# Four consecutive nodes per partition, whole adjacency rows, and a last turn finished tile by tile

## What was changed

Nodes are dealt to partitions four at a time: partition c of group g holds nodes 500g + 4c to 500g + 4c + 3, tile t taking the t-th of each. Loads of `x` and `h0` and stores of the output then move four consecutive 512-byte rows per partition as one run. The rows of an adjacency unit are four apart, and its transposing matmuls read both fp8 operands with a step of four elements where they read consecutive ones. From the fifth unit on an adjacency row is loaded in one piece. In the last turn the products of the last four pairs are kept back and then done for one tile after the other, and the closing work and stores go in three parts (tiles 0 and 1, tile 2, tile 3) instead of two.

```diff
-PITCH = N + 8
-CUT = 2 * 2 * GR + 4
+PITCH = N + 16
+CUT = 2 * 2 * GR + 16
...
-TAIL = (range(0, T - 1), range(T - 1, T))
+TAIL = (range(0, 2), range(2, 3), range(3, 4))
+HELD = 4
...
-        adj_in = [[sem(f"adj_in{i}_{j}") for j in range(2)] for i in range(SLOTS)]
+        adj_in = [sem(f"adj_in{i}") for i in range(SLOTS)]
+        adj_rest = [sem(f"adj_rest{u}") for u in range(FIRST)]
...
-        def tiles(src, g, n=T, lo=0, hi=P):
-
-            return bass.AP(tensor=src.tensor, offset=src.offset + (g * GR + lo) * F,
-                           ap=[[F, hi - lo], [RB * F, n], [1, F]])
+        def tiles(src, g, lo=0, hi=P, t=0, n=T):
+
+            return bass.AP(tensor=src.tensor, offset=src.offset + (g * GR + T * lo + t) * F,
+                           ap=[[T * F, hi - lo], [F, n], [1, F]])
...
             def load_tiles(dst, src, g, done):
 
-                if g < GROUPS - 1:
-                    sp.dma_start(dst, tiles(src, g)).then_inc(done, 16)
-                    return
-                sp.dma_start(dst[:, 0:T - 1], tiles(src, g, T - 1)).then_inc(done, 16)
-                last = bass.AP(tensor=src.tensor, offset=src.offset + (N - RB) * F, ap=[[F, RB], [1, F]])
-                sp.dma_start(dst[0:RB, T - 1], last).then_inc(done, 16)
+                hi = P if g < GROUPS - 1 else RB
+                sp.dma_start(dst[0:hi], tiles(src, g, 0, hi)).then_inc(done, 16)
...
-                    sp.wait_ge(out_ready, d + (len(TAIL) if d == GROUPS - 1 else 1))
                     g = (d + HALF) % GROUPS
-                    for lo, hi in ((0, WIDE), (WIDE, RB)):
-                        sp.dma_start(tiles(out, g, T, lo, hi), xs[lo:hi, g * T:(g + 1) * T, :]
-                                     ).then_inc(out_done, 16)
-            sp.wait_ge(out_done, 16 * 2 * GROUPS)
+                    for i, part in enumerate(TAIL if d == GROUPS - 1 else (range(T),)):
+                        sp.wait_ge(out_ready, d + i + 1)
+                        t, n = part[0], len(part)
+                        for lo, hi in ((0, WIDE), (WIDE, RB)):
+                            sp.dma_start(tiles(out, g, lo, hi, t, n), xs[lo:hi, g * T + t:g * T + t + n, :]
+                                         ).then_inc(out_done, 16)
+            sp.wait_ge(out_done, 16 * 2 * (GROUPS - 1 + len(TAIL)))
...
-            def load(u, piece):
-
-                if u >= SLOTS and piece == 0:
+            def load(u, c0=0, c1=N, rest=None):
+
+                if u >= SLOTS:
                     pool.wait_ge(blk_v, LAST[u - SLOTS] + 1)
-                c0, c1 = ((0, CUT), (CUT, N))[piece]
                 for lo, hi in ((0, WIDE), (WIDE, RB)):
-                    pool.dma_start(abuf[lo:hi, u % SLOTS, c0:c1], adj[u * RB + lo:u * RB + hi, c0:c1]
-                                   ).then_inc(adj_in[u % SLOTS][piece], 16)
+                    rows = bass.AP(tensor=adj.tensor, offset=adj.offset + (u // T * GR + T * lo + u % T) * N + c0,
+                                   ap=[[T * N, hi - lo], [1, c1 - c0]])
+                    pool.dma_start(abuf[lo:hi, u % SLOTS, c0:c1], rows
+                                   ).then_inc(adj_in[u % SLOTS] if rest is None else rest, 16)
 
             def add_parts(p):
 
                                         ).then_inc(summed_a, 1)
 
             pool.wait_ge(x_in[GROUPS - 3], 16)
-            for piece in range(2):
-                for u in range(FIRST):
-                    load(u, piece)
+            for u in range(FIRST):
+                load(u, 0, CUT)
+            for u in range(FIRST):
+                load(u, CUT, N, adj_rest[u])
             for u in range(FIRST, UNITS):
-                load(u, 0)
-                load(u, 1)
+                load(u)
                 if u % T == 0 and u // T >= 2:
                     add_parts(u // T - 2)
...
-                    pe.wait_ge(adj_in[u % SLOTS][0], 32 * (u // SLOTS + 1))
+                    pe.wait_ge(adj_in[u % SLOTS], 32 * (u // SLOTS + 1))
                     if t == 0:
                         pe.wait_ge(pick_in[g % 2], 16 * (g // 2 + 1))
-                if o == 2:
-                    pe.wait_ge(adj_in[u % SLOTS][1], 32 * (u // SLOTS + 1))
+                if o == 2 and u < FIRST:
+                    pe.wait_ge(adj_rest[u], 32)
                 set_free(("octet", s))
                 banks = banks_of(("octet", s))
                 for i in range(KS):
                     k = o * KS + i
-                    c = k // T * GR + k % T * RB
+                    c = k // T * GR + k % T
                     last = nc.tensor.matmul(banks[:, i // 4, i % 4 * RB:(i % 4 + 1) * RB],
-                                            abuf[:, u % SLOTS, c:c + P], pick[:, g % 2, t * RB:(t + 1) * RB],
+                                            abuf[:, u % SLOTS, c:c + T * P:T], pick[:, g % 2, t:GR:T],
                                             start=True, stop=True)
...
+            def products(p, t):
+
+                for j in range(2):
+                    k = 2 * p + j
+                    for m, src in enumerate((mpos, mneg)):
+                        last = nc.tensor.matmul(
+                            acc_b[:, t, m, :], src[:, p % 4, j * GW + t * RB:j * GW + t * RB + P],
+                            xm[:, k, m].rearrange("p h c -> p (h c)"),
+                            start=(k == 0), stop=(k == NT - 1))
+                return last
+
+            def turn(q, first=False, held=0):
+                for p in range(PAIRS - held):
                     if first and p % 2 == 0:
                         pe.wait_ge(xm_set, p // 2 + 1)
                     pe.wait_ge(mp_set, q * PAIRS + (p + 1))
                     for t in range(T):
                         if p == 0 and not first:
                             pe.wait_ge(evac, q * T + (t + 1 - T))
-                        for j in range(2):
-                            k = 2 * p + j
-                            for m, src in enumerate((mpos, mneg)):
-                                last = nc.tensor.matmul(
-                                    acc_b[:, t, m, :], src[:, p % 4, j * GW + t * RB:j * GW + t * RB + P],
-                                    xm[:, k, m].rearrange("p h c -> p (h c)"),
-                                    start=(k == 0), stop=(k == NT - 1))
+                        last = products(p, t)
                         if p == PAIRS - 1:
                             last.then_inc(tile_done, 1)
                     if p < PAIRS - 1:
                     else:
                         pe.wait_ge(tile_done, q * T + T)
                         pe.sem_inc(m_used, 1)
+                if held:
+                    pe.wait_ge(mp_set, q * PAIRS + PAIRS)
+                    pe.wait_ge(mn_set, q * PAIRS + PAIRS)
+                    for t in range(T):
+                        for p in range(PAIRS - held, PAIRS):
+                            last = products(p, t)
+                        last.then_inc(tile_done, 1)
 
             pe.wait_ge(none_left, 2)
             turn(0, first=True)
-            with pe.Fori(1, GROUPS) as q:
+            with pe.Fori(1, GROUPS - 1) as q:
                 turn(q)
+            turn(GROUPS - 1, held=HELD)
...
-            nc.scalar.activation(pick.rearrange("p s (t c) -> p (s t) c", t=T), diag.unsqueeze(1).to_broadcast([P, 2 * T, RB]),
-                                 ACT.Copy, saturate=False).then_inc(pick_set, 1)
+            for s in range(2):
+                nc.scalar.activation(pick[:, s].rearrange("p (c t) -> p c t", t=T),
+                                     diag.unsqueeze(2).to_broadcast([P, RB, T]),
+                                     ACT.Copy, saturate=False).then_inc(pick_set, 1)
...
-            evacuate(GROUPS - 1)
-            for i, tiles in enumerate(TAIL):
-                edgeless(GROUPS - 1, i, tiles)
-                divide(GROUPS - 1, i, tiles)
+            evacuate(GROUPS - 1, range(0, 3))
+            edgeless(GROUPS - 1, 0, TAIL[0])
+            divide(GROUPS - 1, 0, TAIL[0])
+            evacuate(GROUPS - 1, range(3, T))
+            edgeless(GROUPS - 1, 1, TAIL[1])
+            divide(GROUPS - 1, 1, TAIL[1])
+            edgeless(GROUPS - 1, 2, TAIL[2])
+            divide(GROUPS - 1, 2, TAIL[2])
...
+            def last_sums(i):
...
+            last_sums(0)
+            last_mean(0)
+            last_sums(1)
+            last_result(0)
+            last_mean(1)
+            last_sums(2)
+            last_result(1)
+            last_mean(2)
+            last_result(2)
```

More of the change, by code:

```diff
@@ L182, in graph_layers @@
         beyond = at(10360, SLOTS * PITCH // 4).rearrange("p (s c) -> p s c", s=SLOTS)[:, :, N // 4:PITCH // 4]
-        gbuf = at(16620, 1024, F8).rearrange("p (s k c) -> p s k c", s=4, k=KS)
-        gpad = at(16620, 1024, U8).rearrange("p (n c) -> p n c", c=P)[:, :, RB:P]
-        pick = at(17644, 250, F8).rearrange("p (s c) -> p s c", s=2)
+        gbuf = at(16632, 1024, F8).rearrange("p (s k c) -> p s k c", s=4, k=KS)
```

(38 more changed lines are left out.)

## The computation

```python
def reference(x, adj, h0, y, W, a1, a2):           # 5000 nodes, 128 features
    h = jnp.maximum(_layernorm(x), 0.0)
    A = adj * (y @ y.T)                             # edges within a class only
    A = A / jnp.maximum(jnp.sum(jnp.abs(A), axis=1, keepdims=True), 1e-12)
    x = x + 0.9 * (A @ h) + 0.1 * h0
    h = jnp.maximum(_layernorm(x), 0.0)
    Wh = h @ W
    e = jax.nn.leaky_relu(Wh @ a1 + (Wh @ a2).T, negative_slope=0.2)
    att = jax.nn.softmax(jnp.where(adj > 0, e, -9e15), axis=-1)
    return x + jax.nn.relu(att @ Wh)
```

## The kernel as it stood

| what | value |
|---|---|
| median of three runs | 746.54 us |
| the profiled execution, and its span | 746.16 us, 744.4 us |
| TensorE matmul busy | 656.5 us (88%) |
| VectorE, ScalarE busy | 603.6 us (81%), 574.3 us (77%) |
| `fill` matmuls, L463, 128x125 fp8 | x1600, 124.1 us, 222 ns each |
| `add` matmuls, L479, 128x257 fp16 | x1600, 213.2 us, 276 ns each |
| second-phase matmuls, L541 | x3200, 362.4 us |
| adjacency loads issued (L381) | 160, 681 ns of GpSimd each |
| evacuation of one bank (L732) | 0.49 us |
| all 16 DMA engines, 60 to 260 us | busy the whole time |
| all 16 DMA engines, 300 to 330 us | busy 0.20 of the time |

### One profiled run, no edit

How to read it: one execution, slowest core, us unless ns; L and a number is a source line. 1 busy time by engine, 2 the same in 40 slices (tenths; PEclk the granted TensorE clock), 3 DMA queues, 4 the chain that set the end, 5 groups by cost and what they waited for, 6 DMA issues and landing times.

```text
span 744.4 us, 17221 instructions
## 1 busy us (share of the span) xinstructions
PE 656.5 (88%) x6527; PEld 574.0 (77%) x6527; DVE 603.6 (81%) x1312; ACT 574.3 (77%) x789; POOL 134.5 (18%) x193
## 2 busy tenths in 40 slices
PE   0698979989999999952778999999999999999994
PEld 0577969879899999952556888888888888888883
DVE  6766656655766766765999999999999999999993
ACT  4797757757778777743887989797979797979893
POOL 4226325334353552001220000000000000000000
PEclk9999999989999999985999999999999999999998
DMA  8959999999999999411004040404060000000000
GB/s 187 108 68 204 154 178 205 123 212 113 214 110 112 111 105 111 51 30 41 1 2 152 2 152 0 152 0 152 0 207 0 14 0 14 0 14 3 11 12 17
DMA packets 36553, 62.20 MB, mean 84 GB/s; under 512 B 9676, under 2 KB 30078, under 8 KB 35218
## 3 DMA queue, kind: packets, MB, share of 16 engines
q0 software_dynamic: 12800, 25.01, 33.7%
q1 hardware_dynamic: 22678, 36.00, 14.1%
q10 hardware_dynamic: 1020, 0.48, 0.3%
HBM read 121.08 MB, written 15.40 MB: 183 GB/s over the span
## 4 chain that ended last, share of the span: by engine, by line
PE 64%; DMA 15%; DVE 8%; issue 5%; ACT 4%; POOL 3%; ACTq 0%; DVEq 0%
PE ps L541 42%; PE ps L479 13%; DMA arena<-in_adj_dram 13%; PE ps L463 7%; DVE arena L1043 4%; POOL arena L381 2%; ACT mask L654 1%; PE ps L495 1%; DMA arena<-class_code 1%; ACT arena L732 1%; ACT arena L606 1%; DMA class_code<-mask 1%; DVE arena L1056 1%; DMA mask<-in_L_gnn_y_dram 1%; PE ps L488 1%
## 5 line engine op out<-in xcount | busy, mean ns | idle before, releaser
L541 PE MATMUL ps<-arena 128*128 128x258 f16 x3200 | 362.4, 274 | 26.6 <-DVE arena L1056 10.8
L541 PEld LDWEIGHTS ps<-arena 128*128 128x128 bf16 x3200 | 311.1, 98 | 78.0 <-issue 14.0
L1043 DVE SCALAR_TENSOR_TENSOR arena<-arena,mask 128x500 bf16<-128x500 f32 x400 | 282.7, 749 | 0.0
L654 ACT ACTIVATE mask<-ps 128x1000 fp8e5<-128x1000 f32 x200 | 199.5, 1007 | 58.3 <-PE ps L463 56.5
L722 ACT ACTIVATE arena<-arena 128x1000 bf16<-128x1000 bf16 x200 | 198.6, 1037 | 35.2 <-PE ps L541 18.2
L994 DVE TENSOR_SCALAR arena<-mask 128x1000 fp8e5<-128x1000 uint8 x200 | 139.1, 696 | 94.2 <-ACT mask L654 90.9
L479 PE MATMUL ps<-arena 128*128 128x257 f16 x1600 | 213.2, 276 | 1.6 <-DVE arena L994 1.3
L479 PEld LDWEIGHTS ps<-arena 128*128 128x128 fp8e5 x1600 | 149.3, 98 | 21.4 <-DVE arena L994 2.4
L463 PE MATMUL ps<-arena 128*128 128x125 fp8e5 x1600 | 124.1, 222 | 21.3 <-DMA arena<-in_adj_dram 13.7
L381 POOL DMA_DIRECT2D arena<-in_adj_dram x160 | 107.8, 681 | 151.0 <-PE ps L463 133.9
L463 PEld LDWEIGHTS ps<-arena 128*128 128x128 fp8e5 x1600 | 106.3, 100 | 30.9 <-DMA arena<-in_adj_dram 16.5
(11 more groups left out here) (128 smaller groups left out, 263.2 us busy)
## 6 DMA issues: line engine op xcount, KB each, us to landing
arena<-in_adj_dram POOLq DMA_DIRECT2D x40, 327.7 KB, 23.8
mask_spill<-mask SPq DMA_DIRECT2D x5, 2500.0 KB, 13.7
mask<-mask_spill SPq DMA_DIRECT2D x5, 2500.0 KB, 9.0
arena<-in_adj_dram POOLq DMA_DIRECT2D x40, 219.2 KB, 21.6
arena<-f_row SPq DMA_DIRECT2D x10, 250.0 KB, 6.1
xs<-in_x_dram SPq DMA_DIRECT2D x9, 256.0 KB, 5.8
arena<-in_L_gnn_h_dram SPq DMA_DIRECT2D x9, 256.0 KB
out_dram<-xs SPq DMA_DIRECT2D x10, 224.0 KB
```

Of the source, the lines that this page charges most:

```text
L541: last = nc.tensor.matmul(acc_b[:, t, m, :], src[:, p % 4, j * GW + t * RB:j * GW + t * RB + P], xm[:, k, m].rearrange("p h c -> p (h c)") ...
L654: nc.scalar.activation(mask[:, g % HALF, o * KS:(o + 1) * KS, t * RB:(t + 1) * RB].rearrange("p (b k) c -> p b k c", b=2), banks_of(("octe ...
L1043: last = nc.vector.scalar_tensor_tensor(vbuf[:, p % 4, j * GW:(j + 1) * GW], f1b[:, dsn(q % HALF * GW, GW)], nf2[:, k:k + 1], m, ALU.is_gt ...
```

## Timing with the edit

Change in run time: +0.57%.

The changed kernel takes 751.12 us (median of four runs, 749.56 to 751.3) against 746.54 us: ratio 1.0057, 95% interval 1.0037 to 1.0076, so it is slower by about 0.6%. The profiled execution took 751.3 us, its span is 749.5 us, 5.1 us more than before.

What follows compares the result with a forecast made beforehand. Adjacency transfer was taken to bound the kernel from about 50 to 200 us, TensorE afterwards to the end. 746.5 - 2.6 (tail) - 2.4 (start and transfers) = 741.5 us, range 733 to 746.

Steps and rivals of the forecast that it cites:

- strided fp8 reads: Adjacency fills: strongest way to slower; weight loads (106.3 us) taking twice as long, half showing, near 795 us; slower overall: 0.13.
- Long x runs: Start of the kernel, where class codes queue behind x: runs four times as long save perhaps 1 to 2 us.
- Transfers cheaper by 2 to 3 us: Transfer-bound stretch, about 50 to 200 us: h0 runs four times as long save 2 to 3 us.
- a later start of units by up to 2.6 us: Adjacency units start only when the whole row is there, not after two fifths, once up to 2.6 us late.
- the net: Start and adjacency transfers together: about 2 to 3 us gained, part of TensorE's 13.7 us wait for adjacency.
- The tail: End of the kernel: last addition near 739 instead of 741.39, 2.4 us saved; 2.6 us booked in the sum.
- The wait for the last `mpos`: Last turn: with four pairs kept back, TensorE stops at 726.9 and waits 1.0 us for the last mpos.
- tile 3 evacuated: Closing work: TensorE ends near 735.0, tile 3 is evacuated by 735.9, tile 2's mean and sums come between.
- the smaller last store: End of the kernel, last output store: a few tenths of a us saved beyond the tail's 2.4 us.
- The sum: Whole kernel: 746.5 less 2.6 for the tail and 2.4 for start and transfers, 741.5 us.

## Afterwards

### Why the prediction was wrong

The prediction was 741.5 us, faster by 5 us; the kernel became 4.6 us slower.

**Main cause.** The first adjacency multiplication starts later, because the class codes it needs come later, and nothing behind it makes the shift good. In the profiles it starts at 24.1 us instead of 20.9, which makes it the largest single term; the next is the strided fp8 reads, 1.8 us. With four groups of x held back until the class codes were ready, x still in long runs, the changed kernel's first multiplication started at 19.6 us and the kernel took 745.7 us instead of 751.1 (ratio to before 0.9998, 0.9989 to 1.0007). The loss was gone because the start was overpaid, 1.3 us ahead even of the kernel before, while the strided reads still cost 1.8. In other profiles of the same x transfers the start lay at 22.1 and 23.7 us, and in those of the old ones at 20.9, 21.2 and 21.3; by the means (23.3 against 21.1) the start costs about 2.1 us, little more than the strided reads, in the profiled pair 3.2.

**Long x runs were expected to bring the codes forward by 1 to 2 us.** This is the step that failed, by its sign: the codes came 3.2 us later. With long runs all x transfers were issued in 5.1 us instead of 9.0. The three small transfers that the first multiplication needs one after the other (classes in, codes out, codes back in) grew from 3.8, 5.5 and 6.9 us to 4.4, 6.6 and 8.3. Cheaper transfers of a lot of data had been booked as help for the little data that is waited for.

The first two of the three run beside x. The second took 6.2 to 6.7 us in the three profiles with long x runs all issued at once, and 5.1 to 5.5 in the three of the old x transfers. The third can't be slowed by x itself: the queue of x moved nothing from 15 us on, and it ran beside the adjacency loads alone, 4.0 us behind their first issue where it had been 1.7. With gaps of 1.2 to 1.9 us it took 6.9 to 7.3 us in four profiles, with a gap of 3.1 us 7.9. So a delay of the second transfer seems to have been enlarged by the third. The run that held x back changed both, since the adjacency loads wait for a late group of x: it issued them 1.0 us later and the codes' read 0.1 us behind them. It shows that the order of issue in the first 15 us is worth as much as the whole loss; how much of it is the pace of x, the length of its runs or the adjacency loads is not separated. A run with 512-byte pieces of x needed 19.6 us to issue them and was held up by that. The Trainium skill, DMA: Bandwidth & Descriptors, section on queues, rings and completion order, says that each DMA engine takes turns between the queues it has work for, a packet at a time; the growth of the small transfers agrees with that, but no run here shows the turns themselves.

**The shift is carried to the end one for one.** The prediction did not follow it up. The adjacency loads stop when five units are in, and go on only when the first unit's slot is free, at 51.5 us before and 54.7 after. From there the transfers work without a pause until TensorE sets the pace near 200 us. From the first multiplication to a mark at 208.6 us, behind the last adjacency wait, it takes 187.4 to 187.8 us in six of eight profiles, with starts from 19.6 to 28.0 us. Of the two others one is the changed kernel's own (189.3, with 1.7 us from a fall of the clock), the other the profile of the kernel before with only the new tail (191.4), whose execution was its slowest of ten and which had such a fall too, the clock at 0.50 of full speed from 196 to 200 us.

**Transfers cheaper by 2 to 3 us, a later start of units by up to 2.6 us.** Near enough, and they cancel. The prediction's own terms, 1 to 2 us at the start and 2 to 3 of `h0` less 2.6, come to 0.4 to 2.4 us, not to the 2 to 3 that it called the net; it then booked 2.4. With whole adjacency rows as the only change the stretch from first multiplication to mark was 187.6 us, against 187.7. With the pieces put back into the changed kernel it was 187.4. So the 2.8 us that cheaper transfers of rows and `h0` may have saved, by the unit awaited last (3.2 us later at the start, and TensorE was let go for it at 200.97 us instead of 200.56, 0.4 us later), went into the wait for the whole row: TensorE now waits ahead of that unit's first fill, before it waited ahead of the third, two steps on. The medians say a little more: with pieces put back 748.8 us, 2.3 under the changed kernel, with intervals that overlap (1.0021 to 1.0050 and 1.0037 to 1.0076). In the profile nearly all of that is the fall to 1.2 GHz that the changed kernel had behind its last adjacency wait, after 2.4 us of standing still. The run with x held back stood for 2.7 us at the same place and kept its clock, and with the old transfers and only the new tail the clock fell as well, after a wait of 4.2 us. Whether whole rows make the fall more frequent stays open.

**Strided fp8 reads.** They were the prediction's strongest way to the other side, priced at doubled weight loads, 795 us. They are not free, but cost little: a step of eight transposes and eight aggregations takes 1.35 us instead of 1.325, 1.8 us over the 80 steps in which TensorE sets the pace, and nothing to be seen where transfers do. With consecutive reads put back, all else kept (such a kernel leaves out the matching of nodes and features, but does the same work), that stretch fell from 115.0 to 113.2 us and the kernel took 748.2 us (ratio 1.0023, 1.0013 to 1.0034). The mistake was to see only two outcomes for this term, none or double. The Trainium skill, SBUF — State Buffer, section on the DMA port swizzle, in its note on cachelines, has a step of up to 16 one-byte elements as free; here a step of four bytes costs 22 ns in eight multiplications, some 3 ns each on about 55, so the measurement puts it at nearly free.

**The tail, 2.6 us expected.** It brought 1.1 us, less than half: with the new tail alone the kernel took 745.3 us (0.9985, 0.9975 to 0.9996); by the profiles it is 1.4 to 1.8 us in every kernel that has it. The wait for the last `mpos` came as forecast (1.19 us against 1.0). What was left out is the order on ScalarE. It divides tiles 0 and 1 before it evacuates tile 3, and that division waits for VectorE: the last matmul ended at 741.80, the evacuation of tile 3 began at 742.99, and VectorE still had tile 2's sums and result in hand when it ended. The prediction had tile 3 evacuated 0.9 us after the last matmul; it was 2.0. From last matmul to last addition it took 5.5 us, where 4 were reckoned and 7.5 had been, and the kept-back products put the last matmul 1.4 us further behind the last `mpos` (7.35 us, before 5.98). So only 0.6 us are saved up to the last addition, where 2.4 were reckoned; another 0.8 us come from the smaller last store, where a few tenths were.

**The sum.** Between the profiled spans: start +3.2, fall of the clock +1.7, strided reads +1.8, tail -1.5, together +5.1 us up to rounding. The prediction had -2.4 for start and transfers together, with -1 to -2 of it at the start, nothing for the clock and the strided reads, and -2.6 for the tail.

### What to carry to other kernels

Ask of each transfer made larger or quicker to issue what small transfer is waited for at that time, and try holding the large one back until that is issued: one wait on the issuing queue was worth 4.4 us here, as much as the whole change had lost. Look also at what else waits for the large one, here the adjacency loads, which it moved as well. Where buffers limit how far loads run ahead, as here, a late start was not made up afterwards, so the first microseconds counted in full. When several engines share a closing sequence, write down the order of each engine's instructions before pricing the end, not only the chain of one tile.

### Of the hardware, not expected

Long packets on one queue slowed a queue of short ones here. When adjacency rows went whole and `h0` stayed in 512-byte runs, an `h0` load of 256 KB took 32 us to land and VectorE waited for it; with whole rows and `h0` in 2-KB runs, and with pieces and 512-byte runs, the view of the waits shows no wait of VectorE for it. The kernel with whole rows alone took 750.5 us against 746.4.

Reading both fp8 operands in steps of four bytes cost 22 ns per eight matmuls of 125 columns, seen only where TensorE sets the pace.

After waits of 2.4 to 2.7 us at the same fill TensorE fell to 1.2 GHz in the profile of the changed kernel and stayed at 2.4 GHz in three others with the same adjacency loads (x held back, x in short runs, fills read consecutively). It fell also, after a wait of 4.2 us, in the profile of the kernel before with only the new tail, whose transfers are the old ones. So the 1.7 us of such a fall can't be put down to the change.
